# A fused attention and expert kernel: forget gate of the first scans read from SBUF, normalisation and queries moved in the order of the engines, and unread matmuls added in pauses

## What was changed

Four things are done. The scan of units 0 and 16 reads the forget gate from SBUF (`f_s`) and no longer from its copy in PSUM (`fb`), and the wait for the copy moves to units 1 and 17. ScalarE normalises x of tile n+2 (`head_norm`) in the second third of tile n, after the second parts of the values, where it normalised that of tile n+1 at the start of tile n; GpSimd's power for it (`head_rstd`) moves from unit 0 to unit 10. The two evacuations of queries stand in front of `tail_stats`, the statistics of x1, where they stood behind it; GpSimd's power for these statistics (`tail_rstd`) moves from unit 20 to unit 23. TensorE makes matmuls whose results nothing reads: 6 and 5 at the end of attention, 7 and 9 in fold, 16 at the start of the experts.

```diff
@@ gpsimd
-                    if head and u == 0:
-                        head_rstd(n + 1)
+                    if ahead and u == 10:
+                        head_rstd(n + 2)
                     if head and u in (18, 19):
                         third_part(n + 1, u - 18)
-                    if tail and u == 20:
+                    if tail and u == 23:
                         tail_rstd(n - 1)
             head_rstd(0)
+            head_rstd(1)
@@ scalar, during(n, b, tail, head, ahead)
                 if head:
-                    head_norm(n + 1)
+                    turned(n + 1, 1 - b)
                 if tail:
                     tail_sq(n - 1, 1)
-                if head:
-                    turned(n + 1, 1 - b)
-                if tail:
                     tail_rms(n - 1)
                 if head:
                     values(n + 1, 1 - b)
...
                 if head:
                     second_part(n + 1)
+                if ahead:
+                    head_norm(n + 2)
+                if head:
                     thin(n + 1, 1 - b)
                 forget(n, b, 1)
-                if tail:
-                    tail_stats(n - 1)
                 if head:
                     query(n + 1, 1 - b, 0)
                     query(n + 1, 1 - b, 1)
+                if tail:
+                    tail_stats(n - 1)
                 tail_sq(n, 0)
...
             head_stats(1)
+            head_norm(1)
@@ vector, scan(n, b, u)
+                forget_gate = fb[:]
                 if u % D == 0:
+                    forget_gate = f_s[b][:, u // D, :]
+                if u % D == 1:
                     dve.wait_ge(s_fb, n * EG + u // D + 1)
...
-                nc.vector.tensor_tensor_scan(state[:, u % NS, :], fb[:], made,
+                nc.vector.tensor_tensor_scan(state[:, u % NS, :], forget_gate, made,
@@ tensor, end of attention
+            def keep_busy(count):
+                for _ in range(count):
+                    nc.tensor.matmul(vb[0][:], ident[:], w_o[:].rearrange("p c n -> p (c n)"), start=True, stop=True)
+
             for g in range(EG):
                 tail_ms(n, g)
+            keep_busy(6)
             for s in range(SUB):
                 tail_wo(n, s)
+            keep_busy(5)
@@ tensor, fold
+            def keep_busy(count):
+                for _ in range(count):
+                    nc.tensor.matmul(turn[2][:], ident[:], fq[:, 0, 0:512], start=True, stop=True)
+
+            pe.wait_ge(s_dl, NDT)
+            keep_busy(7)
             pe.wait_ge(s_v, 4)
             pe.wait_ge(s_ev, step[0] - BY_ACT)
-            pe.wait_ge(s_dl, NDT)
...
             largest(2)
+            keep_busy(9)
@@ tensor, experts
             hidden(0, 0, 0, 3)
+            for _ in range(16):
+                nc.tensor.matmul(ps_o[:], ones_c[:], m_c[:, 0:512], start=True, stop=True)
             turn(0, 6)
```

More of the change, by code:

```diff
@@ L381, in away_kv, with heavy @@
                 nc.gpsimd.tensor_tensor(kv_p[:, a % 2, :], v_d[:, a % NVD, :], k_s[b][:, u // D, :], ALU.mult).then_inc(s_kvp, 1)
-            def heavy(n, it, b, tail, head):
+            def heavy(n, it, b, tail, head, ahead):
                 pool.wait_ge(s_ppfree, n * PP_STEPS + 9)
@@ L406, in body @@
             def body(it, first, last):
-                heavy(it * 2, it, 0, not first, True)
-                heavy(it * 2 + 1, it, 1, True, not last)
+                heavy(it * 2, it, 0, not first, True, not last)
+                heavy(it * 2 + 1, it, 1, True, not last, not last)
             passes(pool, body)
```

## What the kernel has to compute

```python
def step(S, qkvf):                      # attention, one token
    qt, kt, vt, ft = qkvf
    S = ft[..., :, None] * S + kt[..., :, None] * vt[..., None, :]
    ot = jnp.einsum('bhk,bhkv->bhv', qt, S)
    return (S, ot)
...
q, k = silu(x @ Wq), silu(x @ Wk);  v = x @ Wv;  f = sigmoid(x @ Wf1 @ Wf2)
og = (o * sigmoid(x @ Wg1 @ Wg2)).reshape(b, n, H, D)
og = og * rsqrt(mean(og * og, axis=-1, keepdims=True) + EPS)
return (og.reshape(b, n, e) * norm_weight) @ Wo
...
x = x + attn(layernorm(x))
x = x + ffn(layernorm(x))               # ffn: top 8 of product keys, gelu experts
```

## Where the time went without the edit

| what | value |
|---|---|
| median of 3 runs | 3089.32 us |
| profiled execution, its own time | 3081.25 us |
| its span | 3079.4 us |
| busy over the span: PE, DVE, ACT, POOL | 2648.7, 2733.0, 1882.7, 1893.4 us |
| attention, 160 to 1080 us: DVE, POOL, PE, ACT busy | 831.84, 830.55, 655.27, 474.24 us; clock 0.79 |
| end of attention and fold, 1080 to 1180 us: PE, DVE busy | 64.35, 59.43 us; clock 0.80 |
| start of the experts, 1180 to 1300 us: PE, DVE busy | 71.05, 93.54 us; clock 0.75 |
| experts, 1300 to 3080 us: PE busy | 1765.18 us; clock 1.00 |
| six similarity matmuls (L1702) at 1197 us, and at 1209 us | 2.77 us, 1.46 us |
| one tile's period (a unit in tile n to the same unit of tile n+1) | 701.00 to 765.76 us |

### One profiled run, no edit

One profiled execution on the slowest core, in us unless ns is written; L12 is line 12 of the kernel. 1 busy time (PEld: TensorE's weight loads), 2 busy tenths in 40 slices (PEclk: granted clock), 3 DMA queues, 4 the chain that ended last, 5 costly groups with the idle time before them and its releaser, 6 DMA issues.

```text
span 3079.4 us, 104433 instructions
## 1 busy us (share of the span) xinstructions
PE 2648.7 (86%) x39235; PEld 1948.9 (63%) x39235; DVE 2733.0 (89%) x8176; ACT 1882.7 (61%) x3575; POOL 1893.4 (61%) x2194
## 2 busy tenths in 40 slices
PE   4677767777776564799999999999999999999999
PEld 1222332232232243688888888888888888888888
DVE  4989999899998956899999999999999999999996
ACT  5455555555545233667767767767776776676774
POOL 3999888999889901454555555455555555555554
PEclk8788888787787786899999999999999999999999
DMA  4233333333233230000000000000000000000000
GB/s 143 92 106 110 99 96 95 106 111 102 92 100 95 80 104 13 13 23 23 16 24 23 18 22 23 18 22 23 18 21 23 23 17 23 23 18 22 23 15 16
DMA packets 118569, 156.76 MB, mean 51 GB/s; under 512 B 15168, under 2 KB 82784, under 8 KB 117696
## 3 DMA queue, kind: packets, MB, share of 16 engines
q1 hardware_dynamic: 118208, 151.11, 15.5%
HBM read 104.94 MB, written 33.55 MB: 45 GB/s over the span
## 4 chain that ended last, share of the span: by engine, by line
PE 57%; DVE 2%; issue 1%; POOL 0%; DVEq 0%; ACT 0%; POOLq 0%
PE ps_h L1723 7%; PE ps_a L1737 7%; PE ps_o L1748 7%; PE ps_o L1749 7%; PE ps_o L1750 7%; PE ps_h L1725 7%; PE ps_h L1724 7%; PE ps_s L1702 5%; PE ps_s L1699 1%; DVE i L1804 0%; DVE stage L1875 0%; DVEq L1866 0%; PE ps_s L1711 0%; DVE uh L1862 0%; DVE vl L1865 0%
## 5 line engine op out<-in xcount | busy, mean ns | idle before, releaser
L1525 POOL TENSOR_TENSOR gp<-stage,gp 128x512 f16<-128x512 f32 x512 | 593.9, 1160 | 872.7 <-DVE uh L1862 507.5
L1723 PE MATMUL ps_h<-ext,down_t 128*128 128x128 f16 x4096 | 717.3, 220 | 14.4 <-ACT stage L1615 14.4
L1724 PE MATMUL ps_h<-ext,down_t 128*128 128x128 f16 x4096 | 715.9, 220 | 0.0
L1725 PE MATMUL ps_h<-ext,down_t 128*128 128x128 f16 x4096 | 715.8, 220 | 0.0
L391 POOL TENSOR_TENSOR prod<-state,q_s 128x512 f32<-128x512 f32 x512 | 642.1, 1268 | 91.5 <-DVE state L727 89.6
L1615 ACT ACTIVATE stage<-ps_h,scl 128x512 f32<-128x512 f32 x512 | 350.4, 685 | 468.3 <-PE ps_h L1725 461.8
L1748 PE MATMUL ps_o<-up_s,gp 128*128 128x256 f16 x2048 | 558.5, 273 | 5.2 <-POOL gp L1525 3.2
L1750 PE MATMUL ps_o<-up_s,gp 128*128 128x256 f16 x2048 | 558.6, 273 | 0.0
L1749 PE MATMUL ps_o<-up_s,gp 128*128 128x256 f16 x2048 | 558.5, 273 | 0.0
L1723 PEld LDWEIGHTS ps_h<-ext,down_t 128*128 128x128 f16 x4096 | 401.8, 98 | 49.3 <-ACT stage L1615 14.5
L1875 DVE SCALAR_TENSOR_TENSOR stage<-ps_a,scl,stage 128x512 f32<-128x512 f32 x512 | 381.2, 745 | 45.9 <-PE ps_a L1737 45.8
(11 more groups left out here) (230 smaller groups left out, 5359.3 us busy)
## 6 DMA issues: line engine op xcount, KB each, us to landing
v_d<-v_dram SPq DMA_DIRECT2D x192, 256.0 KB
v_s<-v_p SPq DMA_DIRECT2D x192, 64.0 KB, 2.0
x_in<-in_L_attn_x SPq DMA_DIRECT2D x16, 512.0 KB, 4.0
v_dram<-v_f SPq DMA_DIRECT2D x16, 512.0 KB, 3.1
x_res<-in_L_attn_x SPq DMA_DIRECT2D x16, 512.0 KB, 5.9
x2t_dram<-x2t SPq DMA_DIRECT2D x16, 512.0 KB, 3.0
x_dram<-x SPq DMA_DIRECT2D x16, 512.0 KB, 4.2
exs<-x2t_dram SPq DMA_DIRECT2D x64, 128.0 KB, 2.0
```

The lines of the kernel that those rows point to most:

```text
L1525: nc.gpsimd.tensor_tensor(gp[i][:, 1, :, ts], gh[i][:, j], gp[i][:, 0, :, ts], ALU.subtract).then_inc(s_gl, 1)
L1723: nc.tensor.matmul(out_k, down_t[:, 0, c, l, :], xt[i][:, 0, c, :], start=c == 0, stop=False)
L1724: nc.tensor.matmul(out_k, down_t[:, 0, c, l, :], xt[i][:, 1, c, :], start=False, stop=False)
L1725: last = nc.tensor.matmul(out_k, down_t[:, 1, c, l, :], xt[i][:, 0, c, :], start=False, stop=c == EG - 1)
```

## Expected

In attention VectorE was taken to set the pace, busy 832 of 920 us. The terms were 3089 + 42 (late x2) + 6 (lower clock) - 8 (unread matmuls), rounded down to about 3125 us, between 3040 and 3150.

## On the chip

Run time went up by 2.8%.

The changed kernel takes 3175.49 us (median of 4 runs, 3174.61 to 3181.28), the kernel before 3089.46 us beside it: a ratio of 1.0283, with a 95% interval of 1.0265 to 1.0301. It is slower by 86 us. The range of the prediction ended at 3150 us.

What follows compares the result with a forecast made beforehand.

Steps and rivals of the forecast that it cites:

- x normalised a tile sooner: In attention, TensorE no longer waits at the transposes for normalised x: about 1 us a tile back on VectorE.
- reading the gate from SBUF: In attention's scans of units 0 and 16: predicted to be worth nothing by itself.
- The queries in front: In attention, TensorE no longer waits for the queries' evacuation: about 2.8 us a tile more on VectorE, if nothing else holds.
- x2 comes late: At units 26 and 27, the later power delays x2: queries' saving lost, some 3 us a tile added, about 42 us.
- One way out that the forecast left open: GpSimd reaches unit 23 early enough for x2: both savings stay, 3037 us; a faster kernel had chance 0.25.
- TensorE restarts at a lower clock: After the longer pause before x2's transposes in attention: perhaps half a us a tile more, 6 in the sum.
- The unread matmuls give back 8 us: They fit in TensorE's pauses, and faster matmuls behind them, such as the similarity matmuls, give back an estimated 8 us.

## Looking back

### Why the kernel got slower, and what the prediction missed

The main cause is where GpSimd makes the power of x1's statistics, the inverse root with which ScalarE normalises x1, the sum behind attention, into x2. Moved from unit 20 to unit 23 (of the 32 scans of a tile) it stands behind three more products and one more k*v, 5.0 us, on an engine that has no pause there, and x2, its transposes on TensorE and VectorE follow it. With that one move alone the kernel before went from 3087.07 to 3174.57 us, as slow as the whole change; with it undone alone the changed kernel went from 3175.49 to 3100.07 us.

The steps of the prediction, one by one:

1. *x normalised a tile sooner gives VectorE about 1 us a tile.* Right in direction and near in size: the first half of a tile, up to the scan of unit 16, fell from 33.13 to 32.30 us on the mean of twelve tiles. The change met a new cost just behind it. In the changed kernel the scan of unit 16, which reads its gate from SBUF, ran beside GpSimd's k*v:

```profile
722.38 1.43 DVE L732 TENSOR_TENSOR_SCAN state<-f_s,carry,kv 128x512 f32<-128x512 f32 x1
```

```profile
722.69 2.19 POOL L381 TENSOR_TENSOR kv_p<-v_d,k_s 128x512 f32<-128x512 f32 x1
```

Both take 1.27 us otherwise. With the power back at unit 20 the scan of unit 0, too, took 2.3 to 2.4 us in every other tile, and the first half of a tile was back at 33.12 us on the mean. The Trainium skill, SBUF — State Buffer, section Who interferes with whom, says that a VectorE instruction with two SBUF inputs contends with a GpSimd instruction that reads SBUF; the trace agrees, with 1.43 and 2.19 us in place of 1.27. So reading the gate from SBUF was not free, as the prediction had it.

2. *The queries in front would be worth 2.8 us, and the late power takes that away.* Right that it is taken away, but the late power was not the only obstacle. With the power back at unit 20 the stretch from unit 16 to unit 27 still took 19.9 us where it took 19.8 before (19.85 and 19.61 us on the mean). VectorE no longer waited behind the queries and then met the next waits in line: 1.37 us for GpSimd's k*v of unit 23, and 1.35 us for unit 27 behind x2. The 2.8 us were the size of the two waits, not of what their removal frees.

3. *x2 comes late, VectorE waits for unit 27, some 3 us a tile.* The mechanism is right, and so are the times of the chain: with the first scans of a tile before and a tile after laid on each other, the power ended at 744.1 us (forecast near 744), the normalisation at 747.1 us (forecast near 747), and unit 27's product began at 748.8 us (forecast about 748), against 744.6 us before. That is 4.3 us, as on the mean, and the forecast rounded down what its own times gave, 3.4 us. One way out that the forecast left open, that GpSimd, no longer held up, would reach unit 23 in time for x2, did not come: the power began 4.5 us later in the tile than before.

4. *TensorE restarts at a lower clock, perhaps half a us a tile.* This step failed in size. The stretch from unit 27 to the end of the tile grew from 12.07 to 14.54 us on the mean of twelve tiles, 2.5 us a tile. In a changed tile its granted clock was 0.62 over 14.7 us, and in one before 0.86 over 11.8 us. With seven matmuls that nothing reads put into the pause ahead of it the stretch fell to 12.66 us on the mean, in tiles of 12.3 us at 0.86 and of 13.2 us at 0.74: at least about 1.9 of the 2.5 us are the clock's, and what the other 0.6 us are stays open. TensorE had 11.5 us of work in this stretch of 11.8 us before, with VectorE 11.6 us busy beside it: it has no slack there, so nearly all that the clock adds is seen in the time. The half us rested on no row, though a row at hand had the price, six projection matmuls in 2.74 us behind a pause of 5.51 us and in 1.46 us otherwise. The Trainium skill, TensorE: Matmul & The Clock Gate, section What's actually happening, puts it as "the default state is throttled, and activity releases the throttle"; the trace agrees, with 0.62 behind a pause of 8.65 us and 0.86 in a tile where the pause was filled.

5. *The unread matmuls give back 8 us.* They gave 18.8 us when added alone, so this term was too small, and it pulled the other way from the two above. Its mechanism, faster matmuls behind the filled pauses, gave little: the end of attention got 2.4 us shorter, but the way from the last addition to the covariance sum to the first output sum of the second layer, in which most of these matmuls stand, took 177.3 us where it took 176.2. In the traces 14.9 us of gain lie in the steady part of the second layer, which the prediction did not look at. That so much came of them was luck.

Steps 3 and 4 give 4.3 + 2.5 = 6.8 us a tile, which is what the mean tile grew. The forecast had 3.5 us a tile. The stretch behind unit 27, sized at half a us, accounts for 2.0 us of the difference, and the wait, rounded down to 3 us, for 1.3 us. Attention grew by 107 us in all; 6.3 us of it come once, before the first scan, as ScalarE normalises the second tile's x ahead of the first tile's values, which the forecast left out. The unread matmuls, at 18.8 and not 8 us, hid 11 us of what was missing.

Without the late power the change would still have been a loss in attention: with the power at unit 20 it took 3100.07 us, and the kernel before with only the unread matmuls took 3068.27 us, so the new order and the gate cost 31.8 us together. Some 5.8 us of that come before the first scan, and a tile takes 66.43 us in place of 64.76. The trace shows where: TensorE's two stops of about 5 us a tile did not vanish but moved. With the power at unit 20 it waits 4.9 us a tile for the squares, 4.0 us for GpSimd's products and 4.3 us for x2, the last right ahead of the stretch in which it has no slack, and in every other tile the low clock now falls there (0.64 over 14.7 us; 0.78 over 12.4 us in the tiles between). The new order and the gate were not run apart.

### What to carry to other kernels

Before a piece is moved a few places on an in-order engine, count what comes to stand in front of it and follow its result to the last engine that needs it, above all when that engine already waits for it: here 5.0 us on GpSimd became 6.0 us a tile when the power was moved alone, and 6.8 us with the whole change. Do not book a removed wait as a gain before looking for the wait of the next engine, and price a pause of TensorE by the rows of its matmuls behind such a pause, in the stretch in which they would fall. When a total and a stretch disagree, compare the stretches: a change in one part can move the time of another whose code is the same.

### What the runs showed of the hardware that was not expected

The second layer's steady part, 1786.4 us before, took 1771.5 us in the three kernels with the change's unread matmuls and no others, and 1803.0 us in the one with seven more in attention's loop, though its own instructions are the same and the clock in it 1.00 throughout. The longer ones show pauses of TensorE between matmuls that no semaphore explains: 7.1 us in 18 pauses before, 22.9 us in 27 pauses with the seven more, none above 0.2 us in the three. The kernel before with the power alone moved, whose TensorE program is that of before, had 1789.8 us, near 1786.4. So it goes with TensorE's program as a whole. The traces tell one thing more: a pause comes at most once in a pass of the second layer's loop, always at the same place behind TensorE's branch at the end of the pass (before, branch at 1482.6 us and pause at 1485.8 us, in the matmuls of L1737; with the seven more, 1565.7 and 1568.5 us, in those of L1771). A pass lasts 57.18 us before, 57.74 us with the seven more, and 56.71 us in the three. That speaks for where the code lies rather than for the moment at which the engines fall into step, but no run moves the code alone, and the cause stays open.
